# Second feed-forward products of the first block as three rounded-format products

## The chip, the cores and the metric

The kernel runs on one core of a Trainium2 chip. Its work is written out by hand for each engine: TensorE (PE; the loading of its weights is PEld), VectorE (DVE), ScalarE (ACT), GpSimd (POOL) and SyncE (SP), which issues the transfers. The metric is the device time of one launch in microseconds (us), lower is better.

## The reference

The reference is a small network on 2 x 1024 tokens of width 128: an attention block of two layers, a windowed-attention block of two layers, a third attention block and a mixture of experts. The change touches the feed-forward part of the first block, which runs once in each of its two layers:

```python
xl2 = _ln(x, ln2_g, ln2_b)
hid = xl2 @ w1 + b1
hid = hid * jax.nn.sigmoid(1.702 * hid)
return x + hid @ w2
```

Here x has 2048 rows of 128, w1 is 128 x 512 and w2 is 512 x 128.

## The kernel before, in words

Activations lie transposed: 128 channels on the partitions, 2048 tokens along the free axis, in four chunks of 512 (`CH`, `NCH` = 4). `layer_norm("n2", ...)` opens one `nc.Block`, in which each engine has a program of its own, and the programs are tied together by semaphores. The block first adds the attention's output product to the residual `H`, then normalises, and then runs the feed-forward stage through the functions of `Stage`: `multiply` on PE, `activate` on ACT, `combine` on DVE, `side` on POOL and `fetch` on SP. When a block is over the next one begins, for all engines.

The feed-forward stage has 16 units per layer, unit u = 4c + j being chunk c of the tokens and block j of 128 of the 512 hidden channels. Per unit:

- PE makes the hidden product in a bank of PSUM (`bank[u % 4]`). This one is already done as three products in a rounded format (F32R): the weights and the inputs are each split into an upper part, rounded to that format (`w1h`, `XH`), and a remainder (`w1r`, `XR`), and upper x upper, remainder x upper and upper x remainder are added up (lines 1172, 1173, 1175).
- ACT takes the sigmoid out of PSUM into `sg` (line 1191, two buffers).
- DVE combines: (hidden + bias) * sigmoid into `hb` (line 1206, two buffers).
- PE makes the second product, `down(u)`, in plain f32 (line 1162, shown in the trace as two passes), adding over j into `bank[4 + c]`. When chunk c is complete, DVE adds it to `H` (`add`, line 1199).

PE's program sets the order: hidden product of u, then `down(u - 1)`. In between the engines finish the norm for the later chunks: PE spreads the inverse deviations (`distribute`, line 182), DVE scales (line 285), ACT adds the bias and rounds (`finish`, line 241), DVE makes the remainder (`lower`, line 302).

The split of w1 is done at the block's start: ACT copies into the rounded format (line 1145), POOL subtracts (line 1149). In the second layer only, POOL then has a `side` job: `rope_tables` (lines 954 and 956), tables that the second block will read. In the first layer POOL has nothing else. The first block's earlier stage (`A1`) splits its keys in the same way: ACT copies (line 1087), POOL subtracts (line 1076), and in that stage DVE does the same for the queries (line 1050).

Of the kernel before, what the change touches and what calls it, by code (L numbers as in the profile page):

```python
# [7 lines left out]
P = 128  # L8
# [5 lines left out]
CH = 512  # L14
NCH = T // CH
LAYERS = 2
# [17 lines left out]
F32R = mybir.dt.float32r  # L34
U16 = mybir.dt.uint16
ALU = mybir.AluOpType
ACT = mybir.ActivationFunctionType
# [4 lines left out]
def build(nc, a, out):  # L42
    ctx = ExitStack()
    with ctx, nc.allow_non_contiguous_dma(reason="biases as columns, one element per partition"):
        uses = {}

        def sb(name, shape, dt=F32, stack=ctx):
            uses[name] = uses.get(name, 0) + 1
            return stack.enter_context(nc.sbuf_tensor(name if uses[name] == 1 else f"{name}_{uses[name]}", shape, dt))
# [3 lines left out]
        def sems(phase, names, stack=ctx):  # L53

            if (phase, stack) not in groups:
                groups[phase, stack] = [stack.enter_context(nc.semaphore(f"{phase}_{n}")) for n in names.split()]
            return groups[phase, stack]
# [32 lines left out]
        bank = [psb[:, i, :] for i in range(8)]  # L92
# [9 lines left out]
        Stage = namedtuple("Stage", "flags fetch side multiply activate combine")  # L102
# [843 lines left out]
        def rope_tables(pool, sem):  # L946

            for i in range(2):  # L950
                r = raw[:, i, :, :].rearrange("p s (t d) -> p s t d", d=FD)
                f = tab[:, i, :, :].rearrange("p s (t d) -> p s t d", d=FD)
                s = qks[:, i, :]
                pool.tensor_tensor(f[:, 0], r[:, 0], s.unsqueeze(1).broadcast_to([P, TPS, FD]), ALU.mult)
                for lo, hi in ((0, 32), (32, 0)):
                    last = pool.tensor_tensor(f[:, 1, :, lo:lo + 32], r[:, 1, :, lo:lo + 32],
                                              s[:, hi:hi + 32].unsqueeze(1).broadcast_to([P, TPS, 32]), ALU.mult)
            last.then_inc(sem, 1)
# [9 lines left out]
        with ExitStack() as st:  # L968
# [3 lines left out]
            w2 = sb("A_w2", [P, 4, P], stack=st)  # L972
            g1, b1n, g2, b2n, bv = (sb(f"A_c{n}", [P, 1], stack=st) for n in range(5))
            bq, bk = (sb(f"A_{n}", [P, HEADS], stack=st) for n in ("bq", "bk"))
            bh = sb("A_bh", [P, 4], stack=st)
# [22 lines left out]
            for l in range(LAYERS):  # L998
                with ExitStack() as sa:
# [12 lines left out]
                    with ExitStack() as sc:  # L1012
# [119 lines left out]
                        else:  # L1132
# [1 line left out]
                    full_attention("A2", QH, QL, KH, KL, V3, DH ** -0.5, att, bv[:, 0:1],  # L1134
                                   lambda sp, sem: issue(sp, sem, table_parts(0) + window_weights(0) + [
                                       (mask[:].bitcast(U16), a["c_window"].rearrange("p (v n) -> p v n", v=2))]))
                g = loaded, hid_rdy, sloped, sig_rdy, hid_out, sum_rdy, added, tabled, rested, w_upper, w_rest = sems("A4", "loaded hid_rdy sloped sig_rdy hid_out sum_rdy added tabled rested w_upper w_rest", st)
                with ExitStack() as sa:
                    sg = sb("A_sg", [P, 2, CH], stack=sa)
                    hb = sb("A_hb", [P, 2, CH], stack=sa)  # L1140
                    XH, XR = (sb(f"A_X{n}", [P, T], F32R, stack=sa) for n in "HR")
                    w1h, w1r = (sb(f"A_w1{n}", [P, 4 * P], F32R, stack=sa) for n in "hr")

                    def upper_weights(act):
                        act.activation(w1h[:], w1[:], ACT.Copy).then_inc(w_upper, 1)

                    def lower_weights(pool):
                        pool.wait_ge(w_upper, 1)
                        pool.tensor_tensor(w1r[:], w1[:], w1h[:], ALU.subtract).then_inc(w_rest, 1)

                    def fetch(sp):
                        if l + 1 < LAYERS:
                            sp.wait_ge(loaded, issue(sp, loaded, attention_weights(l + 1)))

                    def side(pool):
                        rope_tables(pool, tabled)

                    def multiply(pe, ready, distribute):
                        def down(u):
                            c, j = divmod(u, 4)  # L1160
                            pe.wait_ge(hid_out, u + 1)
                            last = pe.matmul(bank[4 + c], w2[:, j, :], hb[:, u % 2, :], start=(j == 0), stop=(j == 3))
                            last.then_inc(sum_rdy, 1)
                        for u in range(4 * NCH):
                            c, j = divmod(u, 4)
                            if j == 0:
                                pe.wait_ge(ready, c + 1)
                            if u >= 4:
                                pe.wait_ge(hid_out, u - 3)
                            if u == 0:  # L1170
                                pe.wait_ge(w_rest, 1)
                            pe.matmul(bank[u % 4], w1h[:, j * P:(j + 1) * P], XH[:, cs(c)], start=True, stop=False)
                            pe.matmul(bank[u % 4], w1r[:, j * P:(j + 1) * P], XH[:, cs(c)], start=False, stop=False)
                            pe.wait_ge(rested, c + 1)
                            pe.matmul(bank[u % 4], w1h[:, j * P:(j + 1) * P], XR[:, cs(c)], start=False, stop=True).then_inc(hid_rdy, 1)
                            if u in (0, 1, 2):
                                distribute(1 + u)
                            if u:
                                down(u - 1)
                        down(4 * NCH - 1)  # L1180

                    def activate(act, finish):
                        act.activation(bhs[:], bh[:], ACT.Copy, scale=1.702).then_inc(sloped, 1)
                        finish(0)
                        act.activation(warm[:], eps[:, 0:1], ACT.Sigmoid)
                        act.wait_ge(sloped, 1)
                        for u in range(4 * NCH):
                            act.wait_ge(hid_rdy, u + 1)
                            if u >= 2:
                                act.wait_ge(hid_out, u - 1)  # L1190
                            act.activation(sg[:, u % 2, :], bank[u % 4], ACT.Sigmoid, bias=bhs[:, u % 4:u % 4 + 1],
                                           scale=1.702).then_inc(sig_rdy, 1)
                            if u < 3:
                                finish(1 + u)

                    def combine(dve, scale, lower):
                        def add(c):
                            dve.wait_ge(sum_rdy, 4 * c + 4)
                            dve.tensor_tensor(H[:, cs(c)], H[:, cs(c)], bank[4 + c], ALU.add).then_inc(added, 1)
                        for u in range(4 * NCH):  # L1200
                            if u in (1, 2):
                                scale(1 + u)
                            dve.wait_ge(sig_rdy, u + 1)
                            if u >= 2:
                                dve.wait_ge(sum_rdy, u - 1)
                            dve.scalar_tensor_tensor(out=hb[:, u % 2, :], in0=bank[u % 4], scalar=bh[:, u % 4:u % 4 + 1],
                                                     in1=sg[:, u % 2, :], op0=ALU.add, op1=ALU.mult).then_inc(hid_out, 1)
                            if u in (2, 5, 6):
                                lower((2, 5, 6).index(u) + 1)
                            if u >= 5 and u % 4 == 1:  # L1210
                                add(u // 4 - 1)
                        add(NCH - 1)
                    summed, = sems("project", "summed")

                    def spare(sp):
                        sp.wait_ge(summed, NCH)

                    def project(pe):
                        for c in range(NCH):
                            pe.matmul(bank[4 + c], wo[:], att[:, cs(c)], start=True, stop=True).then_inc(summed, 1)  # L1220

                    def attend(dve, moved):
                        for c in range(NCH):
                            dve.wait_ge(summed, c + 1)
                            dve.tensor_tensor(H[:, cs(c)], H[:, cs(c)], bank[4 + c], ALU.add).then_inc(moved, 1)

                    layer_norm("n2", H, XL, g2[:, 0:1], b2n[:, 0:1], entry=Entry([summed], spare, project, attend, None, None),
                               split=Split(XH, XR, rested, upper_weights, lower_weights),
                               then=Stage(g, fetch, side if l + 1 == LAYERS else None, multiply, activate, combine))


        HEADS, DH = 8, 64
# [4 lines left out]
        with ExitStack() as st:  # L1237
            layer_norm("n3", X, H, add=H, shifted=XL)

            for l in range(LAYERS):  # L1240
# [200 lines left out]
                with ExitStack() as sa:  # L1441
                    gl = sb("F_gl", [P, 2, CH], stack=sa)
                    hb = sb("F_hb", [P, 2, CH], stack=sa)
# [455 lines left out]
        with ExitStack() as st:  # L1899
# [86 lines left out]
            with ExitStack() as sa, nc.Block() as block:  # L1986
# [14 lines left out]
                hb = raw_gates[:, 0:2, :]  # L2001
# [456 lines left out]
```

## Time and profile before

| | us |
|---|---|
| median of 3 runs | 1209.27 |
| the runs | 1203.18 to 1210.47 |
| the profiled execution | 1206.43 |
| its span, first to last instruction | 1204.6 |
| PE busy | 1074.0 (89%) |
| DVE busy | 857.7 (71%) |
| ACT busy | 617.3 (51%) |
| POOL busy | 516.7 (43%) |

Times in the profile are us from the span's start, unless marked ns. A row of the timeline has the start, the duration, the engine, the line, the operation, the tile written and those read, the shape, a count where instructions are merged, and in brackets the idle time before and what ended it. The feed-forward stages of the first block lie at about 152 to 183 and 320 to 351 us.

### The profile page before, as it was taken

To read this page: it belongs to the slowest core of one execution; us is meant where nothing else is said; L and a number is where in the kernel's file an instruction comes from. 1 tells how busy PE (TensorE), PEld (TensorE's weight loads), DVE (VectorE), ACT (ScalarE), POOL (GpSimd) and SP (SyncE) were. 2 spreads that over 40 slices of the span, in tenths; PEclk is the share of its full clock that TensorE was granted. 3 is DMA by queue.
4 is the path that set the end of the run, shared out by engine and by line. 5 is a ranking of instruction groups with operands and counts; after the bars stand their busy time and mean duration, and the time that the engine had idled before them with its cause. 6 is when DMAs were issued, how large, how long until landed. Compare 5 with 4: busy or idle time off the path is not lost. (4 is left out here: it accounts for less than half of the span.)

```text
span 1204.6 us, 29628 instructions
## 1 busy us (share of the span) xinstructions
PE 1074.0 (89%) x11763; PEld 711.9 (59%) x11763; DVE 857.7 (71%) x1539; ACT 617.3 (51%) x1416; POOL 516.7 (43%) x453
## 2 busy tenths in 40 slices
PE   6799999899998879998888999876998999988998
PEld 4588655688553448655446856533665454444897
DVE  5788567787567978544886835797467589998655
ACT  3566455666445669544668924500664357754000
POOL 1476302667207985322996521033344047742200
PEclk9899999999999989999998999999999989988999
DMA  3200000200002210011220000000000011100011
GB/s 85 82 1 2 8 7 18 82 1 2 1 1 62 61 31 3 2 72 35 55 59 7 3 15 15 13 4 4 4 5 3 15 25 18 18 14 1 14 30 53
DMA packets 52791, 28.08 MB, mean 23 GB/s; under 512 B 35474, under 2 KB 46268, under 8 KB 52284
## 3 DMA queue, kind: packets, MB, share of 16 engines
q1 hardware_dynamic: 52668, 26.36, 8.8%
q8 instruction: 87, 1.43, 0.5%
q14 instruction: 36, 0.29, 0.1%
HBM read 17.17 MB, written 1.05 MB: 15 GB/s over the span
## 5 line engine op out<-in xcount | busy, mean ns | idle before, releaser
L363 POOL TENSOR_TENSOR A_pr<-A_pr,A_rs 128x1024 f32<-128x1024 f32 x64 | 121.1, 1894 | 57.0 <-DVE A_rs L430 57.0
L467 ACT ACTIVATE A_pr<-psb,A_nm 128x1024 f32<-128x1024 f32 x64 | 71.1, 1111 | 49.9 <-DVE A_nm L424 49.6
L420 DVE TENSOR_REDUCE A_mx<-psb 128x1 f32<-128x1024 f32 x64 | 78.1, 1220 | 8.3 <-PE psb L376 4.5
L1280 POOL TENSOR_TENSOR F_raw<-F_raw,F_rc 128x1024 f32<-128x1024 f32 x32 | 75.6, 2364 | 16.5 <-DVE F_raw L1350 16.0
L2116 PE MATMUL psb<-M_wd,M_gates 128*128 128x128 f32 x512 | 70.7, 282 | 0.0
L2050 PE MATMUL psb<-XL,M_wu 128*128 128x512 f32 x128 | 69.3, 624 | 1.2 <-ACT M_ST L2174 1.2
L2116 PEld LDWEIGHTS psb<-M_wd,M_gates 128*128 128x128 f32 x512 | 65.6, 195 | 3.9 <-DVE M_gates L2348 2.1
L2053 PE MATMUL psb<-XL,M_wg 128*128 128x512 f32 x128 | 67.5, 609 | 0.0
L2348 DVE TENSOR_TENSOR M_gates<-M_hall,psb 128x512 f32<-128x512 f32 x64 | 43.9, 687 | 33.1 <-PE psb L2111 33.0
L1298 PE MATMUL psb<-F_wqkv,F_hst 128*128 128x512 f32 x128 | 61.3, 601 | 6.2 <-ACT F_hst L1361 4.5
L389 PE MATMUL psb<-ident,A_pr 128*128 128x128 f32 x512 | 66.6, 285 | 0.0
L400 PE MATMUL psb<-A_pt,A_V 128*64 128x128 f32 x1024 | 63.0, 276 | 3.5 <-ACT A_pt L474 3.5
L864 ACT ACTIVATE G_pt<-psb 128x768 f32<-128x768 f32 x64 | 48.4, 808 | 31.0 <-PE psb L828 31.0
L400 PEld LDWEIGHTS psb<-A_pt,A_V 128*64 128x64 f32 x1024 | 55.3, 137 | 14.4 <-issue 10.0
L389 PEld LDWEIGHTS psb<-ident,A_pr 128*128 128x128 f32 x512 | 57.3, 145 | 8.0 <-issue 5.1
L1283 POOL TENSOR_TENSOR F_raw<-F_raw,F_rn 128x1024 f32<-128x1024 f32 x32 | 60.9, 1902 | 2.5
L436 DVE COPY A_pt<-psb 128x512 f32<-128x512 f32 x64 | 44.3, 692 | 23.9 <-PE psb L389 23.8
L1076 POOL TENSOR_TENSOR A_KL<-A_kf,A_KH 128x512 fp32r<-128x512 f32 x16 | 21.0, 1314 | 93.8 <-ACT A_KH L1087 93.8
L1309 PE MATMUL psb<-ident,F_raw 128*128 128x128 f32 x256 | 35.4, 282 | 28.5 <-POOL F_raw L1283 28.5
L2219 POOL TENSOR_TENSOR M_hall<-M_hall,M_gates 128x512 f32<-128x512 f32 x36 | 45.7, 1270 | 33.1 <-ACT M_gates L2166 33.1
L1309 PEld LDWEIGHTS psb<-ident,F_raw 128*128 128x128 f32 x256 | 27.6, 142 | 53.5 <-POOL F_raw L1283 53.5
L1344 DVE TENSOR_REDUCE psb<-F_sq 128x16 f32<-128x1024 f32 x32 | 39.1, 1223 | 24.8 <-ACT F_sq L1367 23.9
(396 smaller groups left out, 2974.8 us busy)
## 6 DMA issues: line engine op xcount, KB each, us to landing
F_VS<-F_V SPq DMA_DIRECT2D x62, 128.0 KB, 2.3
F_raw<-in_c_xpos_dram SPq DMA_DIRECT2D x3, 1024.0 KB, 4.8
F_wqkv<-in_L_ffn_wqkv_dram SPq DMA_DIRECT2D x3, 768.0 KB, 7.3
A_w<-in_L_attn_w_dram SPq DMA_DIRECT2D x4, 256.0 KB, 3.6
M_wu<-in_L_ffn_Wup_dram SPq DMA_DIRECT2D x16, 64.0 KB, 2.0
M_wg<-in_L_ffn_Wgate_dram SPq DMA_DIRECT2D x16, 64.0 KB, 2.1
M_wd<-in_L_ffn_Wdown_dram SPq DMA_DIRECT2D x16, 64.0 KB, 1.7
M_sel<-in_c_select_dram SPq DMA_DIRECT2D x16, 64.0 KB, 1.9
```

The costliest lines, as they stand in the source:

```text
L363: pool.tensor_tensor(p, p, rs[:, u % 2:u % 2 + 1].broadcast_to([P, SEQ]), ALU.mult).then_inc(scaled, 1)
L389: last = pe.transpose(psb[:, turn_bank(u, a2), j * P:(j + 1) * P], pr[:, u % NP, k * P:(k + 1) * P], ident[:])
L400: last = pe.matmul(outview(n)[64 * h:64 * h + 64, :], V[:, (b * TPS + k) * 2 + h, :], pt[:, n % 2, h, k, :], start=(k == 0), stop=(k == KB ...
L420: dve.tensor_reduce(mx[:, u % 2:u % 2 + 1], sview(u), AX, ALU.max).then_inc(maxed, 1)
L467: act.activation(pr[:, u % NP, :], sview(u), ACT.Exp, bias=nm[:, u % 2:u % 2 + 1], scale=scale, accum_out=su[:, u % 2:u % 2 + 1]).then_inc ...
L1280: pool.tensor_tensor(rs[:, o, :], rs[:, o, :], rc[:, o, :], ALU.add).then_inc(unit, 1)
L1283: pool.tensor_tensor(rs[:, o, :].rearrange("p (h d) -> p h d", d=DH), rs[:, o, :].rearrange("p (h d) -> p h d", d=DH), rn[:, o, :].unsquee ...
L1298: pe.matmul(bank[2 * o + i], hst[:, o, :], F_wqkv[:, i * HD:(i + 1) * HD], start=True, stop=True)
L1309: last = pe.transpose(psb[:, 5 + i // 4, (i % 4) * P:(i % 4 + 1) * P], rs[:, o, i * P:(i + 1) * P], ident[:])
L2050: pe.matmul(bank[k], wu[:, b % 3, :], XL[:, cs(c)], start=True, stop=True).then_inc(up_rdy, 1)
L2053: pe.matmul(bank[k + 1], wg[:, b % 3, :], XL[:, cs(c)], start=True, stop=True).then_inc(gate_rdy, 1)
L2116: last = pe.matmul(psb[:, 4 + c, j * P:(j + 1) * P], hb[:, c % 2, j * P:(j + 1) * P], wd[:, o, :], start=False, stop=True, skip_group_chec ...
```

## The change

The second product is done like the first, as three products in the rounded format. `w2` is split at the block's start, as `w1` is. For each unit ACT copies `hb` into `HH` in the rounded format (`upper`), POOL subtracts to get the remainder `HR` (in `side`, now in both layers), and PE multiplies w2h x HH, w2r x HH and w2h x HR. `hb`, `HH` and `HR` have three buffers. `down` now stands two units behind the hidden product instead of one. ACT's copy of unit u - 1 stands behind its sigmoid of unit u. DVE's `add` moves by one unit. In the second layer `rope_tables` stands behind POOL's loop over the 16 units.

```diff
@@ first block, feed-forward stage @@
                 with ExitStack() as sa:
                     sg = sb("A_sg", [P, 2, CH], stack=sa)
-                    hb = sb("A_hb", [P, 2, CH], stack=sa)
+                    hb = sb("A_hb", [P, 3, CH], stack=sa)
+                    HH, HR = (sb(f"A_H{n}", [P, 3, CH], F32R, stack=sa) for n in "HR")
+                    w2h, w2r = (sb(f"A_w2{n}", [P, 4, P], F32R, stack=sa) for n in "hr")
...
                     def upper_weights(act):
                         act.activation(w1h[:], w1[:], ACT.Copy).then_inc(w_upper, 1)
+                        act.activation(w2h[:], w2[:], ACT.Copy).then_inc(w_upper, 1)
 
                     def lower_weights(pool):
                         pool.wait_ge(w_upper, 1)
                         pool.tensor_tensor(w1r[:], w1[:], w1h[:], ALU.subtract).then_inc(w_rest, 1)
+                        pool.wait_ge(w_upper, 2)
+                        pool.tensor_tensor(w2r[:], w2[:], w2h[:], ALU.subtract).then_inc(w_rest, 1)
...
                     def side(pool):
-                        rope_tables(pool, tabled)
+                        for u in range(4 * NCH):
+                            pool.wait_ge(hid_upper, u + 1)
+                            if u >= 3:
+                                pool.wait_ge(sum_rdy, u - 2)
+                            pool.tensor_tensor(HR[:, u % 3, :], hb[:, u % 3, :], HH[:, u % 3, :], ALU.subtract).then_inc(hid_rest, 1)
+                        if l + 1 == LAYERS:
+                            rope_tables(pool, tabled)
 
                     def multiply(pe, ready, distribute):
                         def down(u):
                             c, j = divmod(u, 4)
-                            pe.wait_ge(hid_out, u + 1)
-                            last = pe.matmul(bank[4 + c], w2[:, j, :], hb[:, u % 2, :], start=(j == 0), stop=(j == 3))
-                            last.then_inc(sum_rdy, 1)
+                            if u == 0:
+                                pe.wait_ge(w_rest, 2)
+                            pe.wait_ge(hid_upper, u + 1)
+                            pe.matmul(bank[4 + c], w2h[:, j, :], HH[:, u % 3, :], start=(j == 0), stop=False)
+                            pe.matmul(bank[4 + c], w2r[:, j, :], HH[:, u % 3, :], start=False, stop=False)
+                            pe.wait_ge(hid_rest, u + 1)
+                            pe.matmul(bank[4 + c], w2h[:, j, :], HR[:, u % 3, :], start=False, stop=(j == 3)).then_inc(sum_rdy, 1)
...
-                            if u:
-                                down(u - 1)
+                            if u >= 2:
+                                down(u - 2)
+                        down(4 * NCH - 2)
                         down(4 * NCH - 1)
...
+                        def upper(u):
+                            act.wait_ge(hid_out, u + 1)
+                            if u >= 3:
+                                act.wait_ge(sum_rdy, u - 2)
+                            act.activation(HH[:, u % 3, :], hb[:, u % 3, :], ACT.Copy).then_inc(hid_upper, 1)
                         for u in range(4 * NCH):
                             act.wait_ge(hid_rdy, u + 1)
...
                             if u < 3:
                                 finish(1 + u)
+                            if u:
+                                upper(u - 1)
+                        upper(4 * NCH - 1)
...
-                            if u >= 2:
-                                dve.wait_ge(sum_rdy, u - 1)
-                            dve.scalar_tensor_tensor(out=hb[:, u % 2, :], in0=bank[u % 4], scalar=bh[:, u % 4:u % 4 + 1],
+                            if u >= 3:
+                                dve.wait_ge(hid_rest, u - 2)
+                            dve.scalar_tensor_tensor(out=hb[:, u % 3, :], in0=bank[u % 4], scalar=bh[:, u % 4:u % 4 + 1],
...
-                            if u >= 5 and u % 4 == 1:
+                            if u >= 6 and u % 4 == 2:
                                 add(u // 4 - 1)
...
-                               then=Stage(g, fetch, side if l + 1 == LAYERS else None, multiply, activate, combine))
+                               then=Stage(g, fetch, side, multiply, activate, combine))
```

The stage's group of semaphores gets two more, `hid_upper` and `hid_rest`.

## Rows read from the trace of the kernel before

**Rows 1.** Stretch of the first layer: us; busy PE, PEld, DVE, ACT, POOL; clock.
```profile
152.00:183.00 31.00, 29.14 (x92) 15.12 (x92) 18.76 (x27) 14.72 (x22) 0.00 (x0) 1.00 0.01 3
```
**Rows 2.** Timeline, first layer, one step of the loop.
```profile
160.91 1.12 PE L1162 MATMUL psb<-A_hb,A_w 128*128 128x512 f32 x2
...
162.10 0.40 PE L1173 MATMUL psb<-A_XH,A_w1r 128*128 128x512 f32 x1
...
162.34 0.39 PE L1175 MATMUL psb<-A_XR,A_w1h 128*128 128x512 f32 x1
...
162.77 0.69 ACT L1191 ACTIVATE A_sg<-psb,A_bhs 128x512 f32<-128x512 f32 x1 [0.99 <-PE psb L1175]
...
163.49 0.75 DVE L1206 SCALAR_TENSOR_TENSOR A_hb<-psb,A_bh,A_sg 128x512 f32<-128x512 f32 x1 [0.93 <-ACT A_sg L1191]
...
164.29 0.30 PEld L1162 LDWEIGHTS psb<-A_hb,A_w 128*128 128x128 f32 x2 [0.29 <-DVE A_hb L1206]
```
**Rows 3.** Timeline, first layer, a rounded matmul that had to wait.
```profile
153.16 0.49 PE L1175 MATMUL psb<-A_XR,A_w1h 128*128 128x512 f32 x1
```
**Rows 4.** Timeline, first layer, ACT: sigmoid of unit 1 and the norm's next piece.
```profile
155.48 0.67 ACT L1191 ACTIVATE A_sg<-psb,A_bhs 128x512 f32<-128x512 f32 x1
...
156.10 0.72 ACT L241 ACTIVATE A_XH<-XL,A_c 128x512 fp32r<-128x512 f32 x1
```
**Rows 5.** Timeline, second layer's stage A1, one split of keys.
```profile
197.88 0.63 ACT L1087 ACTIVATE A_KH<-A_kf 128x512 fp32r<-128x512 f32 x1
...
198.59 1.28 POOL L1076 TENSOR_TENSOR A_KL<-A_kf,A_KH 128x512 fp32r<-128x512 f32 x1 [0.63 <-ACT A_KH L1087]
```
**Rows 6.** Timeline, second block: PE released by POOL.
```profile
374.44 1.90 POOL L1283 TENSOR_TENSOR F_raw<-F_raw,F_rn 128x1024 f32<-128x1024 f32 x1
...
376.40 1.15 PE L1309 MATMUL psb<-ident,F_raw 128*128 128x128 f32 x8
```
**Rows 7.** Timeline, first layer, sigmoids of units 3 and 15.
```profile
159.38 0.69 ACT L1191 ACTIVATE A_sg<-psb,A_bhs 128x512 f32<-128x512 f32 x1
...
179.78 0.69 ACT L1191 ACTIVATE A_sg<-psb,A_bhs 128x512 f32<-128x512 f32 x1 [0.86 <-PE psb L1175]
```
**Rows 8.** Timeline, end of the first layer's block.
```profile
182.47 0.69 DVE L1199 TENSOR_TENSOR H<-H,psb 128x512 f32<-128x512 f32 x1 [1.22 <-PE psb L1162]
...
183.48 1.95 PE L167 MATMUL psb<-H,centre 128*128 128x512 f32 x4 [1.05 <-PEq L137]
```
**Rows 9.** Timeline, second layer, POOL's tables, first and last row.
```profile
311.04 1.27 POOL L954 TENSOR_TENSOR F_tab<-F_raw,F_qks 128x512 f32<-128x512 f32 x1
...
314.85 1.42 POOL L956 TENSOR_TENSOR F_tab<-F_raw,F_qks 128x256 f32<-128x256 f32 x2
```
**Rows 10.** Timeline, end of stage A1 and start of the scores, second layer.
```profile
212.24 1.58 POOL L1076 TENSOR_TENSOR A_KL<-A_kf,A_KH 128x512 fp32r<-128x512 f32 x1 [0.82 <-ACT A_KH L1087]
...
214.16 0.50 PE L376 MATMUL psb<-A_KH,A_QH 64*128 64x512 f32 x2 [2.95 <-PEq L137]
...
215.39 0.43 PE L376 MATMUL psb<-A_KH,A_QL 64*128 64x512 f32 x2
```
**Rows 11.** Timeline, the same start in the first layer.
```profile
45.87 0.80 PE L376 MATMUL psb<-A_KH,A_QH 64*128 64x512 f32 x2 [3.58 <-PEq L137]
...
48.14 0.66 PE L376 MATMUL psb<-A_KH,A_QL 64*128 64x512 f32 x2
```
**Rows 12.** Stretches of 1 us, columns as in rows 1.
```profile
46.00:47.00 1.00, 1.00 (x6) 0.87 (x8) 0.00 (x0) 1.00 (x1) 0.00 (x0) 0.50 0.60 74
...
214.00:215.00 1.00, 0.83 (x8) 0.83 (x10) 0.00 (x0) 0.87 (x1) 0.00 (x0) 1.00 0.00 0
```
**Rows 13.** Timeline, first layer, ACT's first square after the split of w1.
```profile
144.77 0.60 ACT L223 ACTIVATE n_sq<-psb 128x512 f32<-128x512 f32 x1 [2.59 <-PE psb L167]
```
**Rows 14.** Line 1076 in all (ns), and DVE beside its last instruction.
```profile
L1076 POOL TENSOR_TENSOR A_KL<-A_kf,A_KH x16: 1266/1279/1580, 24.6 to 212.2; 128x512 fp32r<-128x512 f32 x16
...
211.41 1.28 DVE L1050 TENSOR_TENSOR A_QL<-A_qf,A_QH 128x512 fp32r<-128x512 f32 x2
```
**Rows 15.** Groups of ACT's instructions: busy us, mean ns of one.
```profile
L1185 ACT ACT_TABLE_LOAD x2 | 2.6, 1283 | 0.0
```

More of the change, by code:

```diff
@@ L1136, in build @@
                                        (mask[:].bitcast(U16), a["c_window"].rearrange("p (v n) -> p v n", v=2))]))
-                g = loaded, hid_rdy, sloped, sig_rdy, hid_out, sum_rdy, added, tabled, rested, w_upper, w_rest = sems("A4", "loaded hid_rdy sloped sig_rdy hid_out sum_rdy added tabled rested w_upper w_rest", st)
+                g = loaded, hid_rdy, sloped, sig_rdy, hid_out, hid_upper, hid_rest, sum_rdy, added, tabled, rested, w_upper, w_rest = sems(
+                    "A4", "loaded hid_rdy sloped sig_rdy hid_out hid_upper hid_rest sum_rdy added tabled rested w_upper w_rest", st)
                 with ExitStack() as sa:
                     sg = sb("A_sg", [P, 2, CH], stack=sa)
-                    hb = sb("A_hb", [P, 2, CH], stack=sa)
+                    hb = sb("A_hb", [P, 3, CH], stack=sa)
+                    HH, HR = (sb(f"A_H{n}", [P, 3, CH], F32R, stack=sa) for n in "HR")
+                    w2h, w2r = (sb(f"A_w2{n}", [P, 4, P], F32R, stack=sa) for n in "hr")
                     XH, XR = (sb(f"A_X{n}", [P, T], F32R, stack=sa) for n in "HR")
```

## The prediction

> **What bounds the kernel now.** I read the stretches first. In the first layer's feed-forward stage, TensorE is busy for 29.14 of 31 us and POOL for none [rows 1]; that looks like a bound by TensorE. The timeline of one step says otherwise. TensorE finishes a hidden product (line 1175) at 162.73, ACT's sigmoid starts at 162.77, VectorE's combine starts at 163.49 and takes 0.75, and the second product starts only at 164.29, when the combine is done [rows 2]. So what repeats is a chain over two steps: sigmoid start to combine start 0.72, combine 0.75, handover 0.05, second product and next hidden product to its end 1.82 (160.91 to 162.73), handover 0.04. The sum is 3.38, that is 1.69 a step. Measured from the sigmoid of unit 3 to that of unit 15 it is (179.78 - 159.38) / 12 = 1.70 [rows 7]. The stage is bound by latency; a shorter product helps only as far as this chain gets shorter.
>
> **The change, part by part.**
>
> *The product itself.* A wait costs a matmul that starts a group 0.10: the waited one lasts 0.49 [rows 3], the following ones 0.39 to 0.40, and they start 0.24 apart, 0.23 elsewhere; I use 0.23 [rows 2]. Of the 1.82, 0.10 + 2 x 0.23 + 0.40 = 0.96 is the wait and the three hidden matmuls, so the f32 product holds TensorE for 0.86. The three rounded matmuls that replace it hold it for 3 x 0.23 = 0.69, and two of them are issued before the wait for POOL's remainder. TensorE's work per step becomes 0.10 + 6 x 0.23 = 1.48.
>
> *The new chain.* The third matmul of unit u needs sigmoid, combine, ACT's copy, POOL's subtraction. In ACT's order the copy of u stands behind the sigmoid of u+1. On TensorE the next hidden product u+3 stands behind that third matmul, and the sigmoid of u+3 waits for it. So again a chain goes round in two steps, from sigmoid u+1 to sigmoid u+3:
> - sigmoid to the next ACT instruction 0.62 [rows 4], copy of the same form 0.63 [rows 5]: 1.25
> - ACT to POOL 0.08, subtraction of the same form 1.28 [rows 5]
> - POOL to TensorE 0.06 [rows 6]
> - third matmul waited and the next hidden product: 0.10 + 3 x 0.23 + 0.40 = 1.19, then 0.04 to the sigmoid [rows 2, 3]
>
> Sum 3.90, or 1.95 a step against 1.70. The 0.63 shorter hold of TensorE on this path (0.86 less 0.23) is in it already; the copy, the subtraction and two handovers, 0.63 + 0.08 + 1.28 + 0.06, more than eat it. VectorE's extra pieces don't enter: the combine ends 1.47 after its sigmoid, while the copy starts at 1.95 + 0.62 = 2.57, which leaves 1.1, more than one add of 0.69 [rows 8]. The three buffers don't bind either: the combine of u+3 wants the subtraction of u, which ends 1.95 + 2.61 = 4.56 after sigmoid u, and could itself start at 3 x 1.95 + 0.72 = 6.57.
>
> *The start.* Up to unit 2 nothing is late. Then ACT does the sigmoid of unit 1 at 155.48, the norm's piece at 156.10 [rows 4], copy 0 from 156.72 to 157.35, POOL from 157.43 to 158.71, third matmul at 158.77, end of the hidden product of unit 3 at 159.96, its sigmoid at 160.00 in place of 159.38 [rows 7]: +0.62. From there 6 x 3.90 leads to unit 15 at 183.40 in place of 179.78: **+3.62 per layer**.
>
> *The end of a layer.* Now it is 3.70 from the last sigmoid to the next block's first matmul (179.78 to 183.48) [rows 7, 8]. After: copy 14 ends 1.25 after that sigmoid, subtraction 14 runs from 1.33 to 2.61, subtraction 15 from 2.61 to 3.89 (its copy is done at 0.72 + 0.75 + 0.04 + 0.63 = 2.14), matmul to 3.95 + 0.50 = 4.45, add to 4.45 + 0.04 + 0.69 = 5.18, next block 0.32 later: 5.50. **+1.80** in the first layer.
>
> *The tables moved.* In the second layer POOL now builds the rotary tables from 311.04 to 316.27, 5.23 us, in idle time [rows 9]; nothing in this block waits for them. The change puts them behind POOL's loop of 16 waiting subtractions. Whether the block's end waits for POOL is shown one stage earlier: the last POOL instruction ends at 213.82, and TensorE starts the next block at 214.16, 0.34 later, after idling 2.95 [rows 10]. So it does: the tables end at 3.89 + 5.23 = 9.12, next block at 9.46, against 3.70: **+5.76** in place of 1.80 in the second layer. If they were covered it would be 1.80.
>
> *TensorE's clock.* In that wait TensorE idles for 9.46 - 4.45 = 5.0. After an idle 3.58 six groups of score matmuls took from 45.87 to 48.80, 2.93 us, at a granted clock of 0.50, the lower of its two levels (1.2 GHz); the same six took from 214.16 to 215.82, 1.66, after an idle 2.95 [rows 10 to 12]. So the next norm, whose opening is TensorE's work, pays between 0 and 1.27; I take **1.27**, since 5.0 is on the far side of both.
>
> *The weights' split.* One more ACT copy (0.63) and POOL subtraction (1.28) per layer, of the forms above. ACT is idle for 2.59 before 144.77 [rows 13], and the remainder is first wanted at the third matmul of unit 0. Nothing; without that cover 0.63. The moved add (unit 6 in place of 5) is inside VectorE's slack. Two more semaphores to clear: nothing.
>
> *POOL and VectorE at once.* POOL's subtraction has a median of 1.279, but once it took 1.58, while VectorE did a subtraction on two on-chip tiles [rows 14]. That is between 0 and 0.30 per pass. Half of the 16 passes are at or under 1.28, so I take 0. The Trainium skill (SBUF — State Buffer, SBUF: two separate sides) says that a VectorE instruction with two SBUF inputs and a POOL instruction that reads SBUF lock each other out of a shared port pair, and the trace's 1.58 agrees. By that rule the combine, with one input from PSUM, leaves POOL alone, and only the three lower parts in each layer's loop collide; at the 0.30 shown that is 6 x 0.30 = 1.8, and the sum would be 17.9.
>
> **Sum.** First layer 3.62 + 1.80 = 5.42, second 3.62 + 5.76 = 9.38, clock 1.27: **+16.1 us**. The profiled execution took 1206.43, which makes 1222.5; it lies 0.24% under the median of the runs, from which it makes 1225.4. I take **1224**. One per cent of the time is 12.1 us; that is about what a measurement of this kernel can tell from no change.
>
> **Rivals.**
> - *The lag of two units hides ACT and POOL* (not slower): then TensorE's 1.48 sets the step, each layer gains 12 x 0.22 = 2.6 and loses 1.8 at its end, and the tables' 3.96 and the clock's 1.27 stay: 2 x (1.80 - 2.6) + 3.96 + 1.27 = +3.6, 1210 to 1213. Without the tables and clock it would be -1.6. It decides as soon as the chain is under 2 x 1.48 = 2.96; for that POOL's pass would have to take 0.34 in place of 1.28. For it: a product used two steps later. Against it: every row above. 8%.
> - *The block's end doesn't wait for POOL's tables*: 16.1 - 3.96 - 1.27 = +10.9, 1217 to 1220. Against it [rows 10]. 10%.
> - *POOL's pass takes 1.58 throughout*, held up by VectorE: 2 steps take 4.20, so 12 x 0.15 + 2 x 0.30 = 2.4 more per layer: +20.9, 1227 to 1230. 12%.
> - *ACT reloads its table between sigmoid and copy*: 2 x 1.28 [rows 15] on each of 32 steps puts ACT at 1.25 + 2.56 = 3.81 a step: 32 x 2.1 = +67, 1275. Against it: the norm's piece follows a sigmoid with no load between [rows 4]. 2%.
>
> The forecast has 68%, its own range 1217 to 1231 (the two bases, the clock's 0 to 1.27, up to 0.1 a step). Over all cases 8 in 10 lie within **1212 to 1231**: this drops the reload, the far end of a slow POOL and the low half of the first rival. Slower by over 1%: the slow POOL, the reload, and nearly nine tenths of the forecast: 0.74. Within 1%: most of the other two rivals and what the forecast leaves, 0.23. Faster by over 1% needs the first rival and tables that cost nothing, and more: 0.03.
>
> **What would show it.** In the changed profile: sigmoids 1.95 apart in the mean, in both layers; the third down matmul waiting for POOL, not VectorE; ACT's copies starting right behind the next sigmoid; POOL's tables behind the last subtraction in the second layer, with every engine's next block 0.3 after them; a granted clock of 0.5 there. I am wrong if the sigmoids stay at 1.7 or less (the chain is mis-drawn), if the next block starts before the tables end, or if POOL's passes are not near 1.28.

## The result, and the profile after

The changed kernel takes 1224.44 us in the median of four runs (1224.01 to 1226.5); the kernel before takes 1207.05 beside it (four runs, 1203.18 to 1210.47). The ratio is 1.0138, with a 95% interval of 1.0112 to 1.0164: slower, by 17.4 us between the medians. The profiled execution took 1226.5, the longest of the four, 20.1 more than the profiled execution before.

The page of the changed kernel, span and busy times:

```profile
span 1224.7 us, 29812 instructions
...
PE 1079.1 (88%) x11795; PEld 719.8 (59%) x11795; DVE 860.6 (70%) x1539; ACT 635.1 (52%) x1450; POOL 561.2 (46%) x487
```

Against the table of the kernel before, ACT has 17.8 us more work and POOL 44.5, on engines that were half idle. That the time grew all the same says that some of it lies on the path, and the loop shows which. Timeline of the second layer, two steps, from the sigmoid of one unit to that of the unit two later (what answers to [rows 2]):

```profile
341.77 0.69 ACT L1214 ACTIVATE A_sg<-psb,A_bhs 128x512 f32<-128x512 f32 x1 [0.60 <-PE psb L1191]
...
342.36 0.62 ACT L1209 ACTIVATE A_HH<-A_hb 128x512 fp32r<-128x512 f32 x1
...
343.06 1.29 POOL L1166 TENSOR_TENSOR A_HR<-A_hb,A_HH 128x512 fp32r<-128x512 f32 x1 [0.53 <-ACT A_HH L1209]
...
344.40 0.19 PEld L1179 LDWEIGHTS psb<-A_HR,A_w2h 128*128 128x128 f32 x1 [0.58 <-POOL A_HR L1166]
...
345.20 0.40 PE L1191 MATMUL psb<-A_XR,A_w1h 128*128 128x512 f32 x1
...
345.63 0.69 ACT L1214 ACTIVATE A_sg<-psb,A_bhs 128x512 f32<-128x512 f32 x1 [0.60 <-PE psb L1191]
```

Read down, it is the chain: sigmoid to copy 0.59, copy to subtraction 0.70, subtraction to the third matmul 1.34, that matmul and the next hidden product 1.20, to the sigmoid 0.03. Together 3.86 for two steps. The view of waits for this stage (engine and line waited for; us in total, times, longest) names the same links: POOL waits for ACT's copy, TensorE's weight load for POOL, VectorE for the sigmoid.

```profile
POOL A_HR L1166 <- ACT A_HH L1209: 21.5, 15, 12.7
PEld psb L1179 <- POOL A_HR L1166: 11.8, 16, 1.1
DVE A_hb L1232 <- ACT A_sg L1214: 11.6, 12, 1.3
```

In stretches of the loop, TensorE shows as busy all the time before (first fence, the kernel before, second layer) and is not any more (second fence, the changed kernel); columns as in [rows 1].

```profile
327.00:347.00 20.00, 19.87 (x60) 10.24 (x59) 12.16 (x18) 8.19 (x12) 0.00 (x0) 1.00 0.00 1
```

```profile
336.00:359.00 23.00, 19.71 (x73) 12.44 (x72) 13.13 (x17) 14.50 (x24) 15.31 (x13) 1.00 0.00 1
```

The end of the second layer, from the last sigmoid to the next block (what answers to [rows 8, 9]) and the first scaled piece of the norm behind it:

```profile
359.30 0.69 ACT L1214 ACTIVATE A_sg<-psb,A_bhs 128x512 f32<-128x512 f32 x1 [0.86 <-PE psb L1191]
...
360.58 2.51 POOL L1166 TENSOR_TENSOR A_HR<-A_hb,A_HH 128x512 fp32r<-128x512 f32 x2 [0.78 <-ACT A_HH L1209]
...
363.05 1.27 POOL L954 TENSOR_TENSOR F_tab<-F_raw,F_qks 128x512 f32<-128x512 f32 x1
363.68 0.69 DVE L1225 TENSOR_TENSOR H<-H,psb 128x512 f32<-128x512 f32 x1 [2.91 <-PE psb L1179]
...
366.85 1.40 POOL L956 TENSOR_TENSOR F_tab<-F_raw,F_qks 128x256 f32<-128x256 f32 x2
...
368.60 2.90 PE L187 MATMUL psb<-ident,centre 128*128 128x128 f32 x12 [4.96 <-PEq L137]
...
379.68 0.69 DVE L285 TENSOR_TENSOR H<-n_xc,psb 128x512 f32<-128x512 f32 x1
```

The residual is complete at 364.37, and TensorE starts the next block at 368.60, 0.35 after POOL's last table. It has then idled 4.96, and the clock is low. Stretches of 1 us, columns as in [rows 1], the clock third from the right:

```profile
365.00:366.00 1.00, 0.00 (x0) 0.00 (x0) 0.00 (x0) 0.00 (x0) 1.00 (x2) 0.50 0.00 0
...
373.00:374.00 1.00, 1.00 (x3) 0.45 (x2) 0.13 (x1) 0.60 (x1) 0.00 (x0) 0.50 0.00 0
...
375.00:376.00 1.00, 1.00 (x8) 0.78 (x8) 0.47 (x1) 0.49 (x1) 0.00 (x0) 1.00 0.00 0
```

Measured between the same instructions in both traces, the difference splits like this (us):

| stretch | before | after | more | forecast |
|---|---|---|---|---|
| first layer, first upper part to last sigmoid | 28.17 | 32.37 | 4.20 | 3.62 |
| first layer, last sigmoid to next block | 3.70 | 5.40 | 1.70 | 1.80 |
| the next block's norm, up to the attention's first product | 8.85 | 10.22 | 1.37 | 0 |
| that layer's attention | 115.42 | 116.28 | 0.86 | 0 |
| second layer, first upper part to last sigmoid | 28.19 | 31.58 | 3.39 | 3.62 |
| second layer, last sigmoid to next block | 3.70 | 9.30 | 5.60 | 5.76 |
| next norm, first matmul to first scaled piece | 8.20 | 11.08 | 2.88 | 1.27 |

The sum is 20.0 of the 20.1 between the two profiled executions; what lies outside these stretches is 0.4 longer ahead of them and 0.3 shorter behind them. The stretch from the block's start to the first upper part, where the weights are split, is 11.40 before and after.

### The profile page after: what moved, and what is told of

Its sections match the earlier page's. It is cut to its first block and busy times, and to the rows that moved or that the text cites. A ratio compares the mean times of both kernels' runs of the same rounds, so it can differ in the third digit from the quotient of the medians.

```text
span 1224.7 us, 29812 instructions
## 1 busy us (share of the span) xinstructions
PE 1079.1 (88%) x11795; PEld 719.8 (59%) x11795; DVE 860.6 (70%) x1539; ACT 635.1 (52%) x1450; POOL 561.2 (46%) x487
## 3 DMA queue, kind: packets, MB, share of 16 engines
HBM read 17.17 MB, written 1.05 MB: 15 GB/s over the span
## 5 line engine op out<-in xcount | busy, mean ns | idle before, releaser
L1166 POOL TENSOR_TENSOR A_HR<-A_hb,A_HH 128x512 fp32r<-128x512 f32 x32 | 41.5, 1301 | 43.7 <-ACT A_HH L1209 42.4
L2188 ACT ACTIVATE M_hall<-psb,M_bu 128x512 f32<-128x512 f32 x64 | 44.0, 687 | 25.4 <-PE psb L2076 25.4
```

## The experiments

The changed kernel is what each edit starts from, but for the fourth. The first four ran beside one another on a chip where the kernel before took 1206.49 in the median, the other four on one where it took 1208.16. "By rows" is the sum over stretches as in the table above.

**Tables first.** Theory: the block's end waits for POOL's tables only because they stand behind its loop.

```diff
 def side(pool):
+    if l + 1 == LAYERS:
+        rope_tables(pool, tabled)
     for u in range(4 * NCH):
...
-    if l + 1 == LAYERS:
-        rope_tables(pool, tabled)
```

> The changed kernel with POOL's rotary tables ahead of its loop of subtractions again (second layer). If the block's end waited for the tables, and TensorE's idle wait cost it its clock in the next norm: the last sigmoid to the next block falls from 9.30 to 5.4-5.5 us, the next norm's opening keeps clock 1.00 or loses it for a shorter time, and the sum is 4 to 7 us below the changed kernel's 1224.4, so 1217 to 1220. Rival, the tables hold up the first subtractions: they would end at about 326, the first copy comes at 333, so the sigmoid of unit 3 would have to be late; then the time stays at 1224.

Measured: 1218.78, ratio 1.0112 (1.0074 to 1.0151). The steps stay as they were (333.03 to 356.22 for twelve, 1.93 each). Timeline of the second layer's end:

```profile
356.22 0.69 ACT L1214 ACTIVATE A_sg<-psb,A_bhs 128x512 f32<-128x512 f32 x1 [0.87 <-PE psb L1191]
...
361.61 2.86 PE L187 MATMUL psb<-ident,centre 128*128 128x128 f32 x12 [1.05 <-PEq L137]
...
371.46 0.69 DVE L285 TENSOR_TENSOR H<-n_xc,psb 128x512 f32<-128x512 f32 x1
```

5.39 in place of 9.30: the 3.9 of the tables are gone, and this end equals that of the first layer. But the norm's opening still takes 9.85 and not 8.20. The idle time ahead of it is 1.05, no more than before the change, yet the clock is low:

```profile
363.00:364.00 1.00, 1.00 (x6) 1.00 (x6) 1.00 (x3) 0.07 (x1) 0.00 (x0) 0.50 0.00 0
```

What differs from the kernel before is the tail ahead of the 1.05: there TensorE waits for ACT and POOL between its last products. So the tables aren't the only cause of the clock's loss. That it is the tail isn't shown: the first layer of this profile ends in the same tail (5.39) and the same idle time (1.04), and it kept its clock: up to the last sigmoid it took 31.58, the next norm 8.85.

**A lag of three units.** Theory: the loop is bound by the latency of ACT and POOL; one more unit of distance takes them off the path. The rival: TensorE, ACT or POOL is too slow in itself.

```diff
-hb = sb("A_hb", [P, 3, CH], stack=sa)
+hb = sb("A_hb", [P, 4, CH], stack=sa)
...
-        if u >= 2:
-            down(u - 2)
+        if u >= 3:
+            down(u - 3)
+    down(4 * NCH - 3)
     down(4 * NCH - 2)
...
-        if u >= 6 and u % 4 == 2:
+        if u >= 7 and u % 4 == 3:
             add(u // 4 - 1)
```

`HH` and `HR` get a fourth buffer too, and all indices and waits for buffers go by four.

> The changed kernel with the second product three units behind the hidden one and four buffers. Theory, a chain that goes round once in as many steps as the lag allows: 3.90 us are then shared by three steps, 1.30, less than TensorE's 1.48, so sigmoids come every 1.48 to 1.55 in place of 1.93 to 1.95; the ends stay as they are (5.4 and 9.3 us). About 12 x 0.4 to 0.45 per layer, 1213 to 1215. Rival, ACT's and POOL's passes slow the others down or are themselves the bound: sigmoids stay at 1.9, time at 1224.

Measured: 1207.81, ratio 1.0009 (0.9987 to 1.0031), below the expected 1213 to 1215. The last sigmoid of the second layer, and a stretch of its loop:

```profile
342.99 0.69 ACT L1215 ACTIVATE A_sg<-psb,A_bhs 128x512 f32<-128x512 f32 x1 [0.15 <-PE psb L1191]
```

```profile
326.00:343.00 17.00, 16.79 (x71) 12.79 (x70) 12.79 (x17) 14.24 (x25) 16.09 (x13) 1.00 0.01 1
```

From 325.85 to 342.99 a step takes 1.43, less than the 1.48 to 1.55 expected: TensorE is busy for 16.79 of 17 us, and six matmuls 0.23 apart are 1.38, so the 0.10 of a waiting matmul that was counted for each step mostly falls away. From the first upper part to the last sigmoid it is 24.49 in both layers, 3.7 less than before the change. Against the changed kernel's second layer (31.58) that is 7.09 less: 6.06 in the twelve steps, where about 5 were expected, and 1.03 up to unit 3, where nothing was. The ends (5.41 and 9.32) stay as in the changed kernel; the clock costs 1.37 again in the norm behind the first layer, and 1.50 in the one behind the second (9.70 in place of 8.20), half of the changed kernel's 2.88, behind an idle time as long (4.95). Ends and clock together take all of the gain back. The edit adds a buffer as well as a unit of distance, but in the second layer's view of waits no engine of the changed kernel waits for a buffer, which leaves the distance. POOL, at 16.09 of 17, is close to being the next bound.

**Matmuls in the wait.** Theory: the norm behind the tables is slow because TensorE's clock fell in the wait. Sixteen small matmuls, into a bank that nothing reads any more, stand behind the last second product of the second layer; their result is unused.

```diff
         down(4 * NCH - 1)
+        if l + 1 == LAYERS:
+            for i in range(16):
+                pe.matmul(psb[:, 0, 0:P], centre[:], ident[:], start=True, stop=True)
```

> The changed kernel with 16 small matmuls on TensorE (into a PSUM bank that is free) behind the last second product of the second layer, while POOL builds the tables. If it is TensorE's idleness in that wait that costs the clock: the granted clock in the next norm is 1.00, its opening (first matmul to first scaled piece) takes 8.2 us again in place of 11.1, and the time is 2 to 3 us below 1224.4. Rival, the wait alone costs and the norm is slow for another reason: 11.1 stays, 1224.

Measured: 1220.52, ratio 1.0126 (1.0094 to 1.0158), 3.9 under the changed kernel; the kernel before is 0.6 faster on this chip, which leaves 3.4 where 2 to 3 were expected. Timeline (each of the sixteen f32 matmuls shows as two) and a stretch of 1 us of the opening:

```profile
363.08 3.73 PE L1200 MATMUL psb<-ident,centre 128*128 128x128 f32 x32
...
368.24 1.57 PE L187 MATMUL psb<-ident,centre 128*128 128x128 f32 x12 [1.43 <-PEq L137]
...
376.45 0.69 DVE L285 TENSOR_TENSOR H<-n_xc,psb 128x512 f32<-128x512 f32 x1
```

```profile
371.00:372.00 1.00, 1.00 (x8) 0.64 (x6) 0.66 (x1) 0.74 (x2) 0.00 (x0) 1.00 0.00 0
```

The end is as late as before (POOL's tables still set it), but the opening takes 8.21 in place of 11.08, as in the kernel before the change. The clock's price in this place is 2.87.

**The f32 product with the longer lag, alone.** Theory: the kernel before was bound by its own latency, so the lag and the third buffer are worth something without any rounded format. This is the kernel before with these lines:

```diff
-hb = sb("A_hb", [P, 2, CH], stack=sa)
+hb = sb("A_hb", [P, 3, CH], stack=sa)
...
-            if u:
-                down(u - 1)
+            if u >= 2:
+                down(u - 2)
+        down(4 * NCH - 2)
         down(4 * NCH - 1)
...
-            if u >= 2:
-                dve.wait_ge(sum_rdy, u - 1)
+            if u >= 3:
+                dve.wait_ge(sum_rdy, u - 2)
...
-            if u >= 5 and u % 4 == 1:
+            if u >= 6 and u % 4 == 2:
                 add(u // 4 - 1)
```

> The kernel before with its f32 second product, but two units behind the hidden one and three buffers. Theory, the kernel before is bound by a chain over two steps (3.38 us): over three steps that is 1.13 a step, so TensorE's own 0.86 + 0.69 = 1.55 sets the pace in place of 1.70, 12 x 0.15 per layer, 3.6 us below the kernel before (ratio 0.997). Rival, TensorE was the bound already: 1.70 stays, no change.

Measured: 1200.22, ratio 0.9940 (0.9921 to 0.9960), faster than both kernels. Second layer, the last sigmoid, the next block, and a stretch of the loop:

```profile
341.30 0.69 ACT L1192 ACTIVATE A_sg<-psb,A_bhs 128x512 f32<-128x512 f32 x1 [0.86 <-PE psb L1175]
...
345.00 1.58 PE L187 MATMUL psb<-ident,centre 128*128 128x128 f32 x12 [1.05 <-PEq L137]
```

```profile
323.00:341.00 18.00, 18.00 (x60) 10.96 (x59) 11.76 (x17) 8.12 (x12) 0.00 (x0) 1.00 0.00 1
```

A step takes 1.534 (322.89 to 341.30), and the end is 3.70 as before. TensorE is at 18.00 of 18 us, hardly above the 19.87 of 20 at 1.70 a step: records overlap (0.40 long, 0.23 apart), and a matmul that waits has a longer one [rows 3], so the busy share hid the short wait that is gone now. From the first upper part to the last sigmoid the layers take 24.99 and 25.00, 3.2 less each; twice that is 6.4, and the medians differ by 6.3. That is more than the expected 3.6: the twelve steps give 2.0 per layer, and the way up to unit 3 gives another 1.2, which the expectation left out. Against the 1.43 above, the three rounded products are worth 0.10 a step to TensorE once nothing waits.

**Both mends.** The lag of three and the tables first; the diffs are those above.

> Lag of three and four buffers, and the tables ahead of the loop as well. If the two effects are apart and add up, 1207.8 less what the tables cost (3.9 at the block's end, and 1.5 to 2.9 of clock): 1201 to 1204, sigmoids 1.43 apart, 5.4 us from the last sigmoid to the next block in both layers. Rival, the tables now delay the first subtractions, since the loop is faster: the first copy still comes at about 324 to 325, the tables end at about 317.5, so nothing; if they did, 1207.

Measured: 1205.27, ratio 0.9976 (0.9954 to 0.9999), so hardly faster than the kernel before. The expected 1201 to 1204 went by the other chip, where the kernel before is 1.7 faster; against the kernel before it was a gain of 2.5 to 5.5, and 2.9 was measured. By rows: 3.67 and 3.71 less up to the last sigmoid, 1.70 more at each end, 1.66 more for the clock in the second norm (9.86), -2.3 in all against -2.9 between the medians. The rounded product's own gain of 0.10 a step is below what its longer end costs.

**POOL's subtraction twice.** Each subtraction is made first into a tile that nobody reads, then as it was. Theory: the chain holds one pass per two steps, so a second one adds 1.28 per two steps.

```diff
+pool.tensor_tensor(HZ[:, u, :], hb[:, u % 3, :], HH[:, u % 3, :], ALU.subtract)
 pool.tensor_tensor(HR[:, u % 3, :], hb[:, u % 3, :], HH[:, u % 3, :], ALU.subtract).then_inc(hid_rest, 1)
```

> The changed kernel with every POOL subtraction done twice (the first into a tile that nobody reads), 1.23 more per step on the path if POOL's pass is on it. Theory: the two-step chain goes from 3.87 to 5.1, sigmoids 2.55 apart, and two more passes at each end, 2.5: 12 x 0.62 + 2.5 = 10 per layer, 1243 to 1246. POOL itself would be busy 2.5 of 2.55. Rival, POOL's pass is beside the path: 1.93 stays as long as POOL's 2.5 per step allows, so POOL alone sets 2.5; what tells them apart is that TensorE then waits only for POOL and POOL never for ACT, while in the theory POOL still idles before each pair.

Measured: 1247.82, ratio 1.0329 (1.0302 to 1.0356), above the expected 1243 to 1246. The last two steps take 5.09 (376.40 to 381.49), 1.23 more than 3.86. That fits the theory, but POOL is now nearly without a pause (25.59 of 26 us from 355 to 381), and two passes of 1.28 a step would give 5.1 as well: this run doesn't tell a chain from a bound by POOL, and so doesn't show the pass on the path either. An early step took 3.81 (348.90 to 352.71). Two things lengthen it: the pass ahead was held up by 0.46 behind one of VectorE's lower parts (last section), and the granted clock is 0.50 from 349.2 to 356.0, behind TensorE's first waits for POOL:

```profile
351.00:352.00 1.00, 1.00 (x3) 0.76 (x3) 0.00 (x0) 0.00 (x0) 1.00 (x2) 0.50 0.00 0
```

**Copy ahead of the next sigmoid.** Theory: the copy of u behind the sigmoid of u + 1 is the right place; put first, ACT waits in order for VectorE's combine. The rival: the copy starts 0.5 earlier and the steps shrink to 1.6 or 1.7.

```diff
-            if u:
-                upper(u - 1)
-        upper(4 * NCH - 1)
+            upper(u)
```

> The changed kernel with ACT's copy of unit u right behind the sigmoid of u, ahead of the sigmoid of u+1. That takes one step out of the chain (it would allow 1.60 a step), but ACT must now sit through VectorE's combine: from sigmoid to copy 1.51, copy 0.62, so no less than 2.13 between sigmoids. Theory: 2.13, 12 x 0.20 = 2.4 per layer slower than the changed kernel, 1228 to 1230. Rival, the copy's place behind the next sigmoid is what costs: 1.6 to 1.7 a step, 1216 to 1219.

Measured: 1224.39, ratio 1.0125 (1.0097 to 1.0153), below the expected 1228 to 1230. ACT in one step:

```profile
342.09 0.67 ACT L1214 ACTIVATE A_sg<-psb,A_bhs 128x512 f32<-128x512 f32 x1
...
343.58 0.63 ACT L1209 ACTIVATE A_HH<-A_hb 128x512 fp32r<-128x512 f32 x1 [0.82 <-DVE A_hb L1230]
344.11 0.67 ACT L1214 ACTIVATE A_sg<-psb,A_bhs 128x512 f32<-128x512 f32 x1
```

The step is 2.03 (336.00 to 360.34 for twelve): sigmoid to copy 1.49, of which ACT stands 0.82 waiting, copy to sigmoid 0.53. The rival falls. The step was expected at 2.13; most of the difference is the way from the copy to the next sigmoid, 0.53 here where [rows 4] have 0.62 from a sigmoid to ACT's next instruction. By rows it is 2.1 slower than the changed kernel's undisturbed layers; between the medians that difference doesn't show, and why isn't known.

**Remainder on VectorE.** The subtraction goes to VectorE, one unit behind its combine; POOL makes the tables at the block's start, as before the change.

```diff
+def remain(u):
+    dve.wait_ge(hid_upper, u + 1)
+    if u >= 3:
+        dve.wait_ge(sum_rdy, u - 2)
+    dve.tensor_tensor(HR[:, u % 3, :], hb[:, u % 3, :], HH[:, u % 3, :], ALU.subtract).then_inc(hid_rest, 1)
...
     for u in range(4 * NCH):
...
+        if u:
+            remain(u - 1)
...
+    remain(4 * NCH - 1)
     add(NCH - 1)
```

> The changed kernel with VectorE making the remainder (0.68 in place of 1.28), one unit behind its combine, and POOL building only the tables, at the block's start as before. Theory: copy ends 1.25 after the next sigmoid, VectorE comes to it at 1.38, remainder to 2.06, TensorE to 2.11, then 1.23: 3.34 for two steps, 1.67 a step; the ends 1.0 shorter, the tables free: 12 x 0.26 + 1.0 per layer and 4 to 7 for the tables and the clock, 1209 to 1213. Rival, VectorE is overloaded by it (combine, remainder, adds, the norm's pieces): sigmoids stay at 1.9, 1217 to 1219.

Measured: 1210.44, ratio 1.0014 (0.9997 to 1.0030). The time is as expected, the step in the mean isn't: 1.824 (330.33 to 352.22) in place of 1.67. The timeline shows one of the long steps:

```profile
338.31 0.62 ACT L1203 ACTIVATE A_HH<-A_hb 128x512 fp32r<-128x512 f32 x1
...
338.93 0.68 DVE L1219 TENSOR_TENSOR H<-H,psb 128x512 f32<-128x512 f32 x1
...
339.52 0.75 DVE L1231 SCALAR_TENSOR_TENSOR A_hb<-psb,A_bh,A_sg 128x512 f32<-128x512 f32 x1
...
340.18 0.69 DVE L1224 TENSOR_TENSOR A_HR<-A_hb,A_HH 128x512 fp32r<-128x512 f32 x1
```

The copy is done at 338.93, but VectorE's queue has an add and a combine ahead of the remainder, which starts 1.25 later; a lower part of the norm (338.26) stands ahead of these. Behind this, the last lower part, the steps are as expected:

```profile
342.16 0.69 ACT L1208 ACTIVATE A_sg<-psb,A_bhs 128x512 f32<-128x512 f32 x1 [1.22 <-PE psb L1185]
...
352.22 0.69 ACT L1208 ACTIVATE A_sg<-psb,A_bhs 128x512 f32<-128x512 f32 x1 [0.75 <-PE psb L1185]
```

These are six steps of 1.68 each, with adds still among them. So the rival, an overloaded VectorE, holds only as long as VectorE also has the norm's pieces. Behind them the chain drawn with a remainder of 0.68 in place of 1.28 comes out, and this is the run that shows the remainder on the path. The subtraction takes 0.69 there against POOL's 1.28. The ends are 4.46 in both layers and the second norm's opening 8.21: the clock is kept there. By rows it is 5.5 slower than the profile before, by the medians 2.3 slower; I can't say where the 3 us between the two lie, and the interval reaches 3.6.

## Why the prediction was right, and which term was mis-sized

- *The bound is the chain, not TensorE.* Right. The longer lag, with the third buffer and the moved add that go with it, makes the old product faster by 6.3 us.
- *The new chain, 3.90 for two steps.* Right: 3.86 in the rows, 1.93 a step in the second layer against the forecast 1.95. The first layer's 1.95 has some steps at the lower clock in it; with the clock held it is 1.93 there too (the kernel with the tables first). With a shorter remainder the chain gets shorter as drawn (1.68 a step for 1.67). With a lag of three the same operations, at the same durations, need 1.43.
- *The start, +0.62, and the loop, +3.62 per layer.* Right in kind, a little large: 3.39 in the second layer (8.38 in place of 7.79 up to unit 3, then 2.80 of the forecast 3.00), and 3.41 in the first layer of the kernel with the tables first, where the clock held.
- *The ends.* 1.70 and 5.60 for 1.80 and 5.76. That the block's end waits for POOL is shown twice: 0.35 from the last table to TensorE's start, and 3.91 gone with the tables moved. That rival falls.
- *The weights' split, the moved add, the buffers at nothing.* Right for the split (11.40 both times); the others show nowhere.
- *POOL at 1.28.* Right for POOL: 1.288 in the median of 32. The rival with 1.58 falls. But the two engines do collide (last section); it is mostly VectorE that loses, inside its slack.
- *ACT's table.* The copies stand directly behind sigmoids, with no load between.
- *TensorE's clock, 1.27.* This is the term that was mis-sized. I took the price from six pairs of score matmuls, as if the low clock lasted over that much work. It lasted until 374.7, 6.1 us into the block, and TensorE's work on the path up to there took about twice its time: 2.88 in the table, 2.87 by the matmuls in the wait. 1.27 was only the nearest row's figure, not an upper bound. Nor is 2.88 a fixed price: behind an idle time as long (4.95) the clock was back 3.1 us into the block with the lag of three (1.50), and 5.7 us into it with the copy first (2.67).
- *The clock in the first layer, at nothing.* Wrong for the profiled execution: at 160 to 163 and 191 to 193 the granted clock was 0.50, and that goes with about 0.8 of the 4.20 and with the 1.37 of the next norm. The other three executions, 1.9 to 2.5 us shorter, have a mean granted clock of 0.965 to 0.967 against 0.961 here; there is no trace of them. The row shows a fully busy TensorE at the lower level, behind its first waits for ACT and POOL (1.12 and 0.57 us):

```profile
160.00:161.00 1.00, 1.00 (x4) 0.80 (x3) 0.00 (x0) 0.03 (x1) 0.94 (x1) 0.50 0.00 0
```

The terms without the first layer's clock, 3.41 + 1.70 + 3.39 + 5.60 + 2.88, make 17.0, near the 17.4 between the medians; the forecast had 16.1, 1.6 too little for the clock and 0.7 too much for the loops and ends. That the predicted 1224 is the median within half a us owes something to its basis, which lay between the profile and the median. The first rival (the lag hides ACT and POOL) falls for two units; it holds for three.

So the expected gain went like this: TensorE's shorter product is worth 0.10 a step, but two handovers and two passes were put on a path that was already the bound, and the blocks' ends, where nothing is left to hide them, pay for them in full.

The 0.86 in the attention behind the first layer, forecast at nothing, goes with the clock as well. Its scores start behind the same idle time as before the change (2.95), but at the lower level:

```profile
221.88 0.80 PE L376 MATMUL psb<-A_KH,A_QH 64*128 64x512 f32 x2 [2.95 <-PEq L137]
...
224.15 0.66 PE L376 MATMUL psb<-A_KH,A_QL 64*128 64x512 f32 x2
```

The six groups take 2.93, against 1.66 before [rows 10], and the granted clock is 0.50 there for 10 us (221.1 to 231.3), against 3 us before (219.6 to 222.9). The profile of the matmuls in the wait has the same 2.93 and 0.81 more; that with the tables first starts its scores at the full clock and has 0.10. So the prediction's reading, clock kept behind 2.95 and lost behind 3.58, doesn't hold: the same 2.95 has either level behind it.

Left open is what decides on the clock. In the first layer's next norm, behind the same idle 1.05, it fell in the profiles of the changed kernel, of the lag of three, of the matmuls in the wait, of the copy first and of the doubled subtraction, and held in those of the tables first, of both mends and of the remainder on VectorE.

## What to carry to other kernels

A TensorE that is busy for 19.87 of 20 us can still be bound by a chain of handovers; draw the chain round once, and before making a product cheaper try one more unit of distance, which here gave 6.3 us for one buffer. Work that moved onto half-idle engines cost its full latency at each block's end here, and what stood behind it in that engine's queue held up the block as well. Where a wait at a block's end grows, add the lower clock to its price, over all of TensorE's work until the clock is back; behind an idle time of 4.95 us that was 1.5 to 2.9 us here.

## What the runs showed that was not expected

VectorE's lower part of the norm reads two on-chip tiles and took 0.74 to 0.75 in all eight places before, and so it does in the kernel with the remainder on VectorE, where POOL subtracts nothing in the loop. In the changed kernel three of the four in each layer run while POOL subtracts. All eight instructions of this line (ns: shortest, median, longest):

```profile
L302 DVE SCALAR_TENSOR_TENSOR A_XR<-XL,A_c,A_XH x8: 743/990/1739, 152.8 to 343.7; 128x512 fp32r<-128x512 f32 x8
```

One of them beside POOL, in the timeline of the changed kernel's second layer:

```profile
341.24 1.29 POOL L1166 TENSOR_TENSOR A_HR<-A_hb,A_HH 128x512 fp32r<-128x512 f32 x1 [0.76 <-ACT A_HH L1209]
...
341.34 1.73 DVE L302 SCALAR_TENSOR_TENSOR A_XR<-XL,A_c,A_XH 128x512 fp32r<-128x512 f32 x1
```

POOL started first and kept its 1.29; VectorE's instruction, started 0.10 later, ended at 343.07, 0.54 behind POOL's end. The layer's last one, at 343.66, took 1.23 and also ended 0.54 behind the end of a subtraction. The one at 334.73 had started first; it kept its 0.74, and the subtraction that started at 335.24 took 1.39, to 1.16 behind VectorE's end. With POOL's pass doubled both happen in a row: VectorE behind the pass from 346.36 (its record starts 0.04 ahead of that pass, beside the end of the one before), then POOL's next pass behind VectorE, to 1.15 after its end:

```profile
346.32 1.85 DVE L302 SCALAR_TENSOR_TENSOR A_XR<-XL,A_c,A_XH 128x512 fp32r<-128x512 f32 x1
346.36 1.26 POOL L1168 TENSOR_TENSOR A_HR<-A_hb,A_HH 128x512 fp32r<-128x512 f32 x1
...
347.58 1.74 POOL L1167 TENSOR_TENSOR A_HZ<-A_hb,A_HH 128x512 fp32r<-128x512 f32 x1
```

The Trainium skill (SBUF — State Buffer, SBUF: two separate sides) says that of a VectorE instruction with two SBUF inputs and a POOL instruction that reads SBUF, the one that starts first keeps the shared ports to its end and the other stands still. The rows agree: all but 0.21 of VectorE's 0.75, and all but 0.13 of POOL's 1.29, lie behind the other's end. The prediction had used this rule only to lengthen POOL's pass; with POOL first in two meetings of three, it was VectorE's 0.75 that became up to 1.74, in time that VectorE had to spare.
